# Counting the degrees of near graphs with a low digit of 32 values and four parts to a tile

**Profiler page.** The page is one execution under the profiler, slowest core; times in us unless marked ns, Lnnn a source line. Parts: engine busy times, 40 slices in busy tenths (PEclk is TensorE's granted clock), DMA queues, the critical chain, the costliest instruction groups (busy, mean ns, idle before and its releaser), DMA issues. The chain is left out here.

```text
span 3899.2 us, 101820 instructions
## 1 busy us (share of the span) xinstructions
PE 3726.2 (96%) x21719; PEld 3062.5 (79%) x21720; DVE 3310.3 (85%) x9223; ACT 2237.4 (57%) x7655; POOL 2391.0 (61%) x3169
## 2 busy tenths in 40 slices
PE   3899979999999996999999999999999989999999
PEld 2899968888888884666666666666666679999999
DVE  8999979999999996999999999999999745555555
ACT  0577746666666664666666666666666623333333
POOL 0677767788788865666666666666666423333333
PEclk9999989999999997999999999999999979999999
DMA  1788868888888874444444444444444358887886
GB/s 27 228 262 263 264 211 274 273 275 275 272 275 273 274 248 159 162 163 156 161 157 164 155 163 155 163 161 162 162 161 162 130 200 280 280 280 280 281 279 231
DMA packets 436678, 828.59 MB, mean 213 GB/s; under 512 B 32131, under 2 KB 335491, under 8 KB 411396
## 3 DMA queue, kind: packets, MB, share of 16 engines
q1 hardware_dynamic: 398852, 723.88, 54.8%
q0 software_dynamic: 37632, 102.81, 8.9%
HBM read 465.85 MB, written 360.71 MB: 212 GB/s over the span
## 5 line engine op out<-in xcount | busy, mean ns | idle before, releaser
L1664 PE MATMUL tokens_n<-weights_n,y 128*128 128x512 f32 x1564 | 735.3, 593 | 0.0
L1912 POOL TENSOR_TENSOR o_base<-o_x,b_out 128x256 f32<-128x256 f32 x392 | 276.7, 735 | 477.4 <-DVE o_out L1922 448.6
L1082 PE MATMUL agg_n<-got_n,hot_n 128*128 x2352 | 541.5, 380 | 26.8 <-DMA got_n<-messages,src_now_n 23.0
L1442 POOL TENSOR_TENSOR weights_n<-expd_n,inv_total_n 128x512 f32<-128x512 f32 x392 | 456.7, 1165 | 117.3 <-DVE inv_total_n L1537 117.1
L1903 ACT ACTIVATE o_hi<-o_turned 128x512 fp32r<-128x512 f32 x392 | 234.1, 597 | 501.3 <-PE o_turned L1891 501.3
L1082 PEld LDWEIGHTS agg_n<-got_n,hot_n 128*128 128x128 f32 x2352 | 447.2, 190 | 90.5 <-issue 29.8
L1928 DVE TENSOR_TENSOR o_lo<-o_turned,o_hi 128x512 fp32r<-128x512 f32 x392 | 271.4, 692 | 261.9 <-ACT o_hi L1903 261.9
L1628 PE MATMUL agg_n<-got_hi_n,hot_n 128*128 x1176 | 454.0, 416 | 37.4 <-DVE got_n L1519 37.4
L1403 ACT ACTIVATE expd_n<-logits_n,neg_top_n 128x64 f32<-128x64 f32 x1568 | 463.7, 307 | 0.0
L1425 POOL DMA_INDIRECT got_n<-messages,src_now_n x392 | 401.4, 1024 | 96.3 <-issue 59.1
L974 POOL DMA_INDIRECT got_n<-messages,src_now_n x392 | 408.4, 1042 | 84.2 <-issue 57.3
(11 more groups left out here) (195 smaller groups left out, 10214.1 us busy)
## 6 DMA issues: line engine op xcount, KB each, us to landing
slice_weights<-weights_n SPq DMA_DIRECT2D x98, 1024.0 KB, 4.0
o_weights<-slice_weights SPq DMA_DIRECT2D x98, 1024.0 KB, 5.9
t_rows<-in_x SPq DMA_DIRECT2D x98, 512.0 KB, 4.6
messages<-t_out SPq DMA_DIRECT2D x98, 512.0 KB, 3.2
own_n<-messages SPq DMA_DIRECT2D x98, 512.0 KB
base_n<-in_x SPq DMA_DIRECT2D x98, 512.0 KB, 4.8
messages<-out_n SPq DMA_DIRECT2D x98, 512.0 KB, 3.2
z<-base_n SPq DMA_DIRECT2D x98, 512.0 KB, 3.5
```

Source lines behind the costliest of these rows:

```text
L1082: done = pe.matmul(agg[:, j, :], hot[:, b * SLOTS + j, n, :], got[:, bass.ds(k, 1), :].rearrange("p a d -> p (a d)"), start=n == 0, stop=n ...
L1442: pool.tensor_tensor(heads(weights[:, b, j, :]), heads(expd[:, j % 2, :]), per_head(inv_total[:, j % 2, :]), ALU.mult).then_inc(weights_ok, 1)
L1664: done = pe.matmul(tokens[c][:, :], m.y[0:rows, b % 2, j, c * P:(c + 1) * P], weights[0:rows, b, j, :], start=at == 0, stop=at == last_tile)
```

**Timings so far.**

| | before |
|---|---|
| median of 3 runs | 3907.61 us (3903.53 to 3910.19) |
| profiled execution, own time | 3901.08 us |
| its span | 3899.2 us |
| mean granted TensorE clock | 0.983 |
| PE busy, share of the span | 3726.2 us (96%) |
| DVE busy, share of the span | 3310.3 us (85%) |
| first work of `count_near` | 15.12 us |
| last work of `count_near` | 100.40 + 0.32 us |
| granted TensorE clock, 20 to 100 us | 1.00 |

**Computes.**

```python
loops = jnp.arange(n)
src = jnp.concatenate([edge_index[0], loops])
dst = jnp.concatenate([edge_index[1], loops])
deg = jax.ops.segment_sum(jnp.ones(src.shape[0]), dst, num_segments=n)
dinv = jnp.where(deg > 0, jax.lax.rsqrt(jnp.maximum(deg, 1e-12)), 0.0)
norm = dinv[src] * dinv[dst]
x1 = segment_sum((x @ W1)[src] * norm[:, None], dst) + b1
x1 = x1 / norm(x1)
x2 = segment_sum((x1 @ W2)[src] * norm[:, None], dst) + b2
```

**Patch.**

`count_near` splits the destination anew, into its low 5 bits and the rest. The low digit has 32 one-hot columns, and the step (the upper bits less four times the tile's number) has 36, nine tiles of four parts. `counts` becomes 32 rows by 1568 places over four PSUM banks, each zeroed by a matmul first; a tile whose 36 places cross a bank is multiplied in two. There is no ring: both sets of columns are kept whole, built in seven pieces of 56 tiles. The fold follows the first piece, and `finish` the last. Four reads then put the four parts into the 128 rows of `degree`, and the sums of tiles are taken from `degree` less 128. The diff is whole:

```diff
--- before.py
+++ after.py
@@ -324,30 +324,33 @@
 
 
     nt, ng = m.nt, m.ng
-    batch, ring = 8, 6
-    span = 2 * BEHIND + 1
-    batches = nt // batch
+    low, parts = 32, P // 32
+    span = parts * (2 * BEHIND + 1)
+    piece, bank = 56, 512
+    pieces = [(a, min(a + piece, nt)) for a in range(0, nt, piece)]
+    banks = (parts * nt + bank - 1) // bank
     with ExitStack() as ctx:
         sb = lambda n, s, d=F32: ctx.enter_context(nc.sbuf_tensor(f"cn_{n}", s, d))
         new_semaphore = cleared_semaphores(nc, ctx)
         sem = lambda n: new_semaphore(f"cn_{n}")
         ps = lambda n, s: ctx.enter_context(nc.psum_tensor(f"cn_{n}", s, F32))
         folding = Folding(nc, ctx, "near")
+        lo_i, step_i, step_f = sb("lo_i", [P, nt], I32), sb("step_i", [P, nt], I32), sb("step_f", [P, nt])
         lo_b, step_b, column_b, place_b = (
-            sb("lo_b", [P, nt], BF16), sb("step_b", [P, nt], BF16), sb("column_b", [P, P], BF16),
+            sb("lo_b", [P, nt], BF16), sb("step_b", [P, nt], BF16), sb("column_b", [P, low], BF16),
             sb("place_b", [P, span], BF16))
-        hot_lo = sb("hot_lo", [P, ring, batch, P], BF16)
+        hot_lo = sb("hot_lo", [P, nt, low], BF16)
         hot_step = sb("hot_step", [P, nt, span], BF16)
-        none = sb("none", [P, P], BF16)
-        edges, degree, root = sb("edges", [P, nt]), sb("degree", [P, nt]), sb("root", [P, nt])
+        none, all_none = sb("none", [P, low], BF16), sb("all_none", [P, bank], BF16)
+        degree, root = sb("degree", [P, nt]), sb("root", [P, nt])
         ones = sb("ones", [P, 1])
         tile_sum = sb("tile_sum", [P, m.chunks])
         first_i, slot_a, slot_b = (sb(n, [1, nt], I32) for n in ("first_i", "slot_a", "slot_b"))
         pack = [sb(f"pack{i}", [1, ng], I32) for i in range(2)]
-        counts, first_edge = ps("counts", [P, nt]), ps("first_edge", [1, nt])
+        counts, first_edge = ps("counts", [low, banks * bank]), ps("first_edge", [1, nt])
         of_tile = ps("of_tile", [P, m.chunks])
-        consts, split, lo_hot, counted, linked, degree_ok, rooted = (
-            sem(n) for n in ("consts", "split", "lo_hot", "counted", "linked", "degree_ok", "rooted"))
+        consts, split, hot_ok, counted, linked, degree_ok, rooted = (
+            sem(n) for n in ("consts", "split", "hot_ok", "counted", "linked", "degree_ok", "rooted"))
         copied, summed, lessened, folded_ok = (sem(n) for n in ("copied", "summed", "lessened", "folded_ok"))
         block = ctx.enter_context(nc.Block())
         rows = lambda k: min(P, nt - k * P)
@@ -358,30 +361,34 @@
 
         @block.gpsimd
         def _(pool):
-            pool.iota(column_b[:, :], [[1, P]], base=0, channel_multiplier=0,
+            pool.iota(column_b[:, :], [[1, low]], base=0, channel_multiplier=0,
                       allow_small_or_imprecise_dtypes=True).then_inc(consts, 1)
-            pool.iota(place_b[:, :], [[1, span]], base=-BEHIND, channel_multiplier=0,
+            pool.iota(place_b[:, :], [[1, span]], base=-parts * BEHIND, channel_multiplier=0,
                       allow_small_or_imprecise_dtypes=True).then_inc(consts, 1)
             pool.memset(none[:, :], 0.0).then_inc(consts, 1)
+            pool.memset(all_none[:, :], 0.0).then_inc(consts, 1)
             pool.memset(ones[:, :], 1.0).then_inc(consts, 1)
 
         @block.vector
         def _(dve):
-            dve.tensor_copy(lo_b[:, :], m.lo_f[:, :]).then_inc(split, 1)
-            dve.tensor_tensor(step_b[:, :], m.hi_f[:, :], m.tile_number[:, :], ALU.subtract).then_inc(split, 1)
+            dve.tensor_scalar(lo_i[:, :], m.dst_i[:, :], low - 1, None, ALU.bitwise_and).then_inc(split, 1)
+            dve.tensor_scalar(step_i[:, :], m.dst_i[:, :], 5, None, ALU.logical_shift_right).then_inc(split, 1)
             dve.wait_ge(split, 2)
+            dve.tensor_copy(lo_b[:, :], lo_i[:, :]).then_inc(split, 1)
+            dve.tensor_copy(step_f[:, :], step_i[:, :]).then_inc(split, 1)
+            dve.wait_ge(split, 4)
+            dve.scalar_tensor_tensor(step_b[:, :], m.tile_number[:, :], -float(parts), step_f[:, :], ALU.mult, ALU.add
+                                     ).then_inc(split, 1)
+            dve.wait_ge(split, 5)
             dve.wait_ge(consts, 2)
-            dve.tensor_tensor(hot_step[:, :, :], step_b[:, :, None].to_broadcast([P, nt, span]),
-                              place_b[:, None, :].to_broadcast([P, nt, span]), ALU.is_equal).then_inc(split, 1)
-            for i in range(batches):
-                wait(dve, counted, batch * (i - ring + 1) + 1 if i >= ring else 0)
-                dve.tensor_tensor(hot_lo[:, i % ring, :, :],
-                                  lo_b[:, i * batch:(i + 1) * batch, None].to_broadcast([P, batch, P]),
-                                  column_b[:, None, :].to_broadcast([P, batch, P]), ALU.is_equal).then_inc(lo_hot, 1)
-                if i == 1:
+            for i, (a, z) in enumerate(pieces):
+                dve.tensor_tensor(hot_step[:, a:z, :], step_b[:, a:z, None].to_broadcast([P, z - a, span]),
+                                  place_b[:, None, :].to_broadcast([P, z - a, span]), ALU.is_equal).then_inc(hot_ok, 1)
+                dve.tensor_tensor(hot_lo[:, a:z, :], lo_b[:, a:z, None].to_broadcast([P, z - a, low]),
+                                  column_b[:, None, :].to_broadcast([P, z - a, low]), ALU.is_equal).then_inc(hot_ok, 1)
+                if i == 0:
                     folding.lessen(dve, m, lessened)
-                if i == batches * 3 // 4:
-                    folding.finish(dve, m, lessened, folded_ok)
+            folding.finish(dve, m, lessened, folded_ok)
 
             links = [0]
 
@@ -391,13 +398,15 @@
                 done.then_inc(linked, 1)
                 dve.wait_ge(linked, links[0])
 
-            dve.wait_ge(counted, nt + 1)
-            dve.tensor_copy(edges[:, :], counts[:, :]).then_inc(copied, 1)
-            dve.tensor_scalar(degree[:, :], counts[:, :], 1.0, 1e-12, ALU.add, ALU.max).then_inc(degree_ok, 1)
+            dve.wait_ge(counted, 1)
+            by_part = counts[:, 0:parts * nt].rearrange("a (t b) -> a t b", b=parts)
+            for b in range(parts):
+                dve.tensor_scalar(degree[b * low:(b + 1) * low, :], by_part[:, :, b], 1.0, None, ALU.add
+                                  ).then_inc(degree_ok, 1)
             dve.wait_ge(summed, 1)
             for k in range(m.chunks):
-                last = dve.tensor_copy(tile_sum[0:rows(k), k:k + 1], of_tile[0:rows(k), k:k + 1])
-                last.then_inc(copied, 1)
+                dve.tensor_scalar(tile_sum[0:rows(k), k:k + 1], of_tile[0:rows(k), k:k + 1], -float(P), None, ALU.add
+                                  ).then_inc(copied, 1)
             dve.wait_ge(rooted, 1)
             dve.reciprocal(m.dinv[:, :], root[:, :]).then_inc(degree_ok, 1)
             dve.wait_ge(summed, 2)
@@ -416,31 +425,38 @@
 
         @block.scalar
         def _(act):
-            act.wait_ge(degree_ok, 1)
+            act.wait_ge(degree_ok, parts)
             act.activation(root[:, :], degree[:, :], ACT.Sqrt).then_inc(rooted, 1)
 
         @block.tensor
         def _(pe):
-            pe.wait_ge(consts, 4)
-            pe.wait_ge(split, 3)
-
-            pe.matmul(counts[:, :], none[:, :], step_b[:, :], start=True, stop=False).then_inc(counted, 1)
-            for e in range(nt):
-                if e % batch == 0:
-                    pe.wait_ge(lo_hot, e // batch + 1)
-                a, z = max(0, e - BEHIND), min(nt, e + BEHIND + 1)
-                pe.matmul(counts[:, a:z], hot_lo[:, e // batch % ring, e % batch, :],
-                          hot_step[:, e, a - e + BEHIND:z - e + BEHIND], start=False, stop=e == nt - 1
-                          ).then_inc(counted, 1)
-                if e == nt // 2:
+            pe.wait_ge(consts, 5)
+
+            def last_of(e, x):
+
+                return e == nt - 1 or parts * (e + 1 - BEHIND) >= (x // bank + 1) * bank
+
+            for k in range(banks):
+                pe.matmul(counts[:, k * bank:(k + 1) * bank], none[:, :], all_none[:, :], start=True, stop=False)
+            for i, (first, end) in enumerate(pieces):
+                pe.wait_ge(hot_ok, 2 * i + 2)
+                for e in range(first, end):
+                    a, z = parts * max(0, e - BEHIND), parts * min(nt, e + BEHIND + 1)
+                    cut = z // bank * bank
+                    for x, y in ((a, cut), (cut, z)) if a < cut < z else ((a, z),):
+                        at = x + parts * (BEHIND - e)
+                        done = pe.matmul(counts[:, x:y], hot_lo[:, e, :], hot_step[:, e, at:at + y - x],
+                                         start=False, stop=last_of(e, x))
+                if i == 0:
                     folding.fold(pe, m, lessened, folded_ok)
-
-            pe.wait_ge(copied, 1)
+            done.then_inc(counted, 1)
+
+            pe.wait_ge(degree_ok, parts)
             for k in range(m.chunks):
```

(4 more changed lines are left out.)

**After the run.** The edit saved 0.83% of the run time.

The kernel takes 3872.39 us (median of 6 runs, 3867.97 to 3873.81) where it took 3906.52 us (6 runs). The ratio is 0.9917, with a 95% interval of 0.9907 to 0.9926: 34 us less by the medians. The profiled execution spans 3866.0 us, before 3899.2 us.

A forecast was written before the change was run, and what follows sets the result against it. VectorE's building of hot columns was taken to bound the count stage. Minus 31 us (columns) and minus 8 (ring wait), with 4 us of costs, gave 35 us less: 3872.5 us, 3866 to 3882 with 8 chances in 10.

The forecast's parts named there:

- VectorE is the limit there: Count stage: VectorE's building of hot columns sets the time, 59.7 us in all, while TensorE waits for each batch.
- The columns: VectorE's one-hot building: a tile goes from 9 + 128 to 36 + 32 columns, 26,656 fewer, minus 31 us.
- The ring's wait: Count stage: VectorE stands 8.13 us because the buffers fill while TensorE folds; this goes, minus 8 us.
- the split: Splitting the digits on VectorE: five small passes where there were two, about plus 2 us.
- the reads: Degree, ahead of the tile sums: four quarter reads where there was one copy, about plus 1.7 us.
- TensorE keeps up: Count stage matmuls: 30 ns each, a piece of 56 in 2 to 3 us against 4.2 us for building it.
- The strongest other way: Count stage: 36-column matmuls don't overlap, 171 ns each; with the fold they fill 80 us, kernel about 3920 us.
- The end of the stage: End of the degree stage: from 100.7 to about 66 us, 35 us less, all of it on the path.
- what follows only moves earlier: Stages behind the degree stage: they only start earlier, so its 35 us less count in full.

**Why the prediction was right.**

The change made the kernel 34 us faster, because VectorE, which sets the time of the count stage, now builds 68 one-hot columns for a tile of edges in place of 137, and no longer stands still while TensorE folds the weights. The count stage ended at 64.5 us in place of 100.7 us, 36.2 us earlier. Point by point:

- That VectorE is the limit there: shown. Building the low digit's columns a second time, with TensorE untouched, put 13.6 us on the stage; with 82 columns for a tile in place of 68 it ended 4.1 us later, though there TensorE was as late as VectorE, its matmuls with 64 columns of weights taking 54 ns in place of 28.
- The columns, forecast at 31 us less: VectorE's building took 29.8 us where it had taken 59.7, 29.9 less.
- The ring's wait, forecast at 8 us less: it is gone, and so is the 0.52 us that VectorE had stood for the last counts. With the ring alone made longer in the old kernel, the stage ended 8.95 us earlier and the kernel was 0.26% faster (interval 0.16% to 0.36%).
- The two gains aren't a plain sum. With the new digits but the old ring, the wait grew to 12.2 us, since six batches of narrow columns hold only about 2 us of VectorE's work, and the stage ended at 80.2 us. The new digits alone gave 20.5 us of the stage, the longer ring alone 8.95, the whole change 36.2. The forecast, which added 31 and 8, came out as the change leaves no ring at all.
- The costs, forecast at 2 us for the split and 1.7 for the reads: the two small passes had taken 0.88 us (15.26 to 16.14 us), the five take 2.52 us (14.89 to 17.41 us), so 1.6 us more; the four reads took 2.31 us against 0.57 us for the copy they replace, 1.7 us more.
- That TensorE keeps up: its backlog behind the fold went at 28 ns a matmul (forecast 30), a piece of 56 took 1.6 us (forecast 2 to 3, though 56 times the forecast's own 30 ns is 1.7), and the last one ended about 1 us before VectorE was ready to read. The strongest other way, matmuls that don't overlap and cost 171 ns each, didn't come about.
- The end of the stage was forecast near 66 us, it was 64.5; 0.4 us of that is an earlier start. The forecast said nothing of the clock. TensorE's granted clock fell to 0.50 at the end of the stage, and no cost of it is seen: its last 64 matmuls took 2.03 us, and 2.05 us at a clock of 1.00 with the low digit built twice.

The step that missed is the one that said that what follows only moves earlier. The untouched stages behind took 3.0 us longer in the profiled execution (3801.5 against 3798.5 us): the second convolution's loop took 6.2 us more, and VectorE stopped 23 times, 6.3 us in all, ahead of a pass (`neg_top_n`) where it hadn't stopped before; the mixing stage behind the loop was 5.1 us shorter, and the other stages 1.9 us longer. With seven instructions more on VectorE and nothing else changed, these stops were gone and the loop took 1589.4 us, as before the change. It took 1594.9 us in the kernel with 82 columns, which stops at the same pass, and 1588.4 to 1589.7 us in all four kernels without such a stop ahead of `neg_top_n` or `hot_n`. But the kernel as a whole wasn't measurably faster (0.9908 of the kernel before, against 0.9917). That the total was met so closely is in part luck: the stage gave 1.2 us more than the forecast 35, and what followed took 3.0 us back, which makes the 33.2 us by which the span fell. These 3.0 us are also what the stages behind took more in the old kernel with the longer ring, whose loop was unchanged (1589.7 us), so the sum lies within the spread of single traces, though the loop's share doesn't. The loss behind the stage need not be small. With the new digits and the old ring the loop took 18.5 us more and the kernel gained 4 us in place of 21; nineteen idle instructions more made it 34 us slower still, at most about half of the loop's loss by TensorE's granted clock, which fell below 1.00 in eleven turns of the loop. What decides where such a stop falls isn't shown beyond the length of VectorE's stream, and how the medians split between the count stage and the rest is known only for single traces.

**What to carry to other kernels.**

Where one engine builds one-hot operands for another, write down its columns for a tile: splitting the index evenly (32 + 36 in place of 128 + 9) halves them while the number of matmuls hardly changes (416 for 392). Work of the consumer that lies in between (here a fold of 13.2 us) must be covered by buffers counted in the producer's time, which shrink as the producer gets faster.

Judge such a change by the end of its stage in the trace. Look at the stops marked "issue" (time in which an engine waits for nothing that the profile shows) in later loops before a gain or loss of up to one per cent is put down to the change itself. And compare two variants by their ratios to the same kernel run beside each, not by medians taken at different times: here that kernel's own median lay at 3906.5, 3903.7 and 3900.8 us.

**What the runs showed of the hardware.**

- A few instructions more ahead of a long loop can change that loop's time. In nearly every turn VectorE stops with nothing to wait for: for 2.7 us ahead of `src_now_n` (57 to 59 us in all, in every kernel here), for 0.3 us ahead of `x_n` (6.6 to 7.3 us in all, but 42.7 us in one kernel), and in some kernels for 0.3 us ahead of one more pass (`neg_top_n` or `hot_n`), which changes with the length of the code. The waits of the kernel with 19 more instructions (us in total, times, longest):

```profile
DVE src_now_n L1492 <- issue: 58.6, 21, 3.0
DVE x_n L1513 <- issue: 42.7, 19, 2.6
...
DVE neg_top_n L1566 <- issue: 6.3, 22, 0.3
```

  The Trainium skill ("Runtime: NRT & Kernel Launch", section "Instruction fetch mechanics") says that each engine takes its instructions in blocks through a small memory, and that a taken branch whose target isn't there has to fetch it before going on. The stop once in a turn agrees with that; no run here shows the fetch itself.
- A short stop can cost more than itself, by the order in which two engines begin. Delayed by 0.29 us, VectorE's `hot_n` began 0.13 us behind a pass of GpSimd and took 1.33 us; begun before that pass and joined by it, it took 0.5 to 0.6 us (357 times in the same loop).
- TensorE's granted clock fell in a loop where it had been 1.00, in turns where VectorE's stops had made TensorE stand for 1.0 to 2.1 us: it was 0.69 over one stretch of 4 us behind a stand of 2.07 us, and matmuls took up to 1062 ns in place of 592. In the count stage a clock of 0.50 showed no cost: 64 short matmuls took 2.03 us at 0.50 and 2.05 us at 1.00.
- Reading PSUM (the memory that matmuls write) into 32 rows took as long as into 128: 0.58 us for each of four reads of 392 places (2.31 us), 0.57 us for one of 128 rows, and 0.58 us at 64 rows.
- Building a one-hot column cost VectorE 1.08 ns (4.10 us for a piece of 3808), for rows of 32 and of 36 columns together, and 1.09 to 1.19 ns in the kernel before, for rows of 9 and of 128.
- The short matmuls' distance went with the columns of weights, but not all the way: 28 ns at 32 columns (240 in 6.81 us), 54 ns at 64 (288 in 15.53 us), and only 30 ns at 128 (43 in 1.31 us in the kernel before). The Trainium skill ("TensorE: Matmul & The Clock Gate", section "Weight-path perf modes — Fast Weight Load (FWL) and DoubleRow") says that the fast load of weights is used when there are 128 of them and they aren't fp32; the three distances agree with that. With a digit of 32 values TensorE thus needed about half the time that it needed with one of 64, though it streamed 36 columns in place of 18.
